# Load order and the engine of the last scale step in the closing block of a two-hop graph attention kernel

## What was changed

In the last block SyncE now issues the load of the node rows and the load of the first-layer rows of each lot one after the other; the other closing block keeps its order. The seven shift-and-scale operations of each lot go from VectorE to GpSimd, which waits for a new semaphore that VectorE's reciprocal raises, and GpSimd raises `n_out`. The operation, its operands and its shapes stay.

```diff
@@ -636,7 +636,7 @@
         e_in = [sem(f"e_in{k}") for k in range(NB // 7)]
         r_in = [sem(f"r_in{k}") for k in range(NB // 7)]
         mix_ok, mixw = sem("mix_ok"), sem("mixw")
-        cen_ok, var_ok, eps_ok, dev_ok = (sem(n) for n in ("cen_ok", "var_ok", "eps_ok", "dev_ok"))
+        cen_ok, var_ok, eps_ok, dev_ok, inv_ok = (sem(n) for n in ("cen_ok", "var_ok", "eps_ok", "dev_ok", "inv_ok"))
         n_tr, nrow, nsq, nsum, nroot, rooted, e_new, T_new, eT_new, m_new, m2_new, m3_new, hi_new, mid_new, p_new, tabw, n_out, y_out = (sem(n) for n in (
             "n_tr", "nrow", "nsq", "nsum", "nroot", "rooted", "e_new", "T_new", "eT_new", "m_new", "m2_new", "m3_new", "hi_new", "mid_new", "p_new", "tabw", "n_out", "y_out"))
         hop_n = sem("hop_n")
@@ -994,8 +994,11 @@
                     t0 = tab[0].rearrange("(b p) d -> p b d", p=L)
                     for g in range(NS):
                         sp.dma_start(lot(g), tv[:, part(g), :]).then_inc(e_in[g], 16)
-                    for g in range(NS):
-                        sp.dma_start(res[:, part(g), :], t0[:, part(g), :]).then_inc(r_in[g], 16)
+                        if final:
+                            sp.dma_start(res[:, part(g), :], t0[:, part(g), :]).then_inc(r_in[g], 16)
+                    if not final:
+                        for g in range(NS):
+                            sp.dma_start(res[:, part(g), :], t0[:, part(g), :]).then_inc(r_in[g], 16)
                     for g in range(NS):
                         if not final:
                             sp.wait_ge(e_new, g + 1)
@@ -1015,11 +1018,17 @@
                         sp.dma_start(out[(NB - 1) * L:N, :], res[0:N - (NB - 1) * L, NB - 1, :]).then_inc(y_out, 16)
                         sp.wait_ge(y_out, 16 * (NS + 1))
 
-                if not final:
-                    @block.gpsimd
-                    def _(gp):
+                @block.gpsimd
+                def _(gp):
+                    if not final:
                         gp.wait_ge(tabw, 16 * NS)
                         gather_early(gp, 1)
+                    else:
+                        for g in range(NS):
+                            gp.wait_ge(inv_ok, g + 1)
+                            for b in range(g * NG, (g + 1) * NG):
+                                last = nc.gpsimd.tensor_scalar(res[:, b, :], res[:, b, :], st[:, 4, b:b + 1], st[:, 5, b:b + 1], ALU.add, ALU.mult)
+                            last.then_inc(n_out, 1)
 
                 @block.tensor
                 def _(pe):
@@ -1184,10 +1193,7 @@
 
                     def normal(g):
                         dve.wait_ge(dev_ok, g + 1)
-                        link(nc.vector.reciprocal(st[:, 5, part(g)], st[:, 7, part(g)]))
-                        for b in range(g * NG, (g + 1) * NG):
-                            last = nc.vector.tensor_scalar(res[:, b, :], res[:, b, :], st[:, 4, b:b + 1], st[:, 5, b:b + 1], ALU.add, ALU.mult)
-                        last.then_inc(n_out, 1)
+                        nc.vector.reciprocal(st[:, 5, part(g)], st[:, 7, part(g)]).then_inc(inv_ok, 1)
 
                     if final:
                         for g in range(NS + 2):
```

## The computation

```python
# N = 12500 nodes, D = 64, 212500 edges; two hops
for _ in range(2):
    emb = hop(emb, head, tail, rel_e, W, N)      # attention over the edges, segment sums, + emb
    norm = max(||emb||, 1e-12);  emb = emb / norm
    res = 0.5 * res + emb
y = x + res
out = (y - mean(y)) / sqrt(var(y) + 1e-5)        # layer normalisation over D
```

## Baseline

| what | us |
|---|---|
| median of 3 runs (lowest, highest) | 5495.37 (5487.6, 5495.88) |
| profiled execution: span | 5497.0 |
| VectorE busy, whole span | 4065.0 (74%) |
| GpSimd busy, whole span | 3357.5 (61%) |
| closing block, first load issued | 5393.40 |
| busy from 5430 to 5440: VectorE, ScalarE, GpSimd | 9.32, 6.99, 0.00 |
| node-row loads, issue to landing, median | 4.7 |
| first-layer-row loads, issue to landing, median | 4.8 |

### Profiler output for the unedited kernel

One profiled execution on the slowest core, in us unless ns is written; L12 is line 12 of the kernel. 1 busy time (PEld: TensorE's weight loads), 2 busy tenths in 40 slices (PEclk: granted clock), 3 DMA queues, 4 the chain that ended last, 5 costly groups with the idle time before them and its releaser, 6 DMA issues. The chain is left out here.

```text
span 5497.0 us, 102617 instructions
## 1 busy us (share of the span) xinstructions
PE 3011.6 (55%) x23513; PEld 2363.7 (43%) x23525; DVE 4065.0 (74%) x14407; ACT 1348.8 (25%) x4964; POOL 3357.5 (61%) x3535
## 2 busy tenths in 40 slices
PE   4331114565666666666665676665665666566562
PEld 1221013454544444455554445444444544444451
DVE  9999996677676777777676657767777676777777
ACT  3442222221212122121212432121211212121125
POOL 0000007777777777777777267777777777777770
PEclk9655556777777777777777667777776777777675
DMA  3000003222222222222222522222222222222223
GB/s 66 0 0 0 0 4 89 55 55 53 52 55 55 55 55 51 55 54 55 55 55 51 99 62 55 55 55 55 55 55 54 52 55 55 55 54 55 53 49 71
DMA packets 260902, 276.45 MB, mean 50 GB/s; under 512 B 166869, under 2 KB 175285, under 8 KB 260526
## 3 DMA queue, kind: packets, MB, share of 16 engines
q0 software_dynamic: 112640, 115.57, 10.8%
q1 hardware_dynamic: 147886, 157.55, 9.8%
HBM read 256.78 MB, written 16.09 MB: 50 GB/s over the span
## 5 line engine op out<-in xcount | busy, mean ns | idle before, releaser
L769 POOL DMA_INDIRECT G<-rows,ixs x3456 | 3281.7, 950 | 1072.1 <-issue 1023.2
L939 DVE SCALAR_TENSOR_TENSOR acc<-acc,aS,psY 65x128 f32 x3520 | 1206.4, 343 | 817.1 <-PE psY L833 557.9
L784 PE MATMUL psX<-PT,oht 128*128 x3532 | 946.6, 268 | 1182.8 <-DVE logit L898 1042.1
L833 PE MATMUL psY<-G,wr 128*65 128x128 f32 x7040 | 1287.4, 314 | 182.5 <-DVE acc L939 163.3
L898 DVE CUSTOM_DVE_ANT_0 junk<-psX,G 128x192 f32<-128x192 f32 x3520 | 1157.3, 346 | 221.9 <-DMA G<-rows,ixs 178.7
L784 PEld LDWEIGHTS psX<-PT,oht 128*128 128x128 bf16 x3532 | 410.4, 116 | 1476.5 <-issue 1462.3
L833 PEld LDWEIGHTS psY<-G,wr 128*65 128x65 f32 x7040 | 896.5, 163 | 272.9 <-issue 237.1
L787 PE MATMUL psX<-v2lo,oht 128*128 128x128 bf16 x3532 | 958.4, 271 | 0.0
L786 PE MATMUL psX<-v,oht 128*128 128x128 bf16 x3532 | 956.5, 271 | 0.0
L785 PE MATMUL psX<-PTlo,oht 128*128 x3532 | 934.7, 265 | 0.1
L862 ACT ACTIVATE wr<-G,wS 128x64 f32<-128x64 f32 x3520 | 862.9, 334 | 0.0
(11 more groups left out here) (176 smaller groups left out, 2281.2 us busy)
## 6 DMA issues: line engine op xcount, KB each, us to landing
tb<-types_lin SPq DMA_DIRECT2D x222, 512.0 KB
G<-rows,ixs POOLq DMA_INDIRECT x3520, 2.4
G<-rows SPq DMA_DIRECT2D x28, 224.0 KB, 4.7
res<-rows SPq DMA_DIRECT2D x28, 224.0 KB, 4.8
mt<-marks_d SPq DMA_DIRECT2D x110, 48.1 KB
rows<-G SPq DMA_DIRECT2D x2, 1568.0 KB, 12.4
rows<-G SPq DMA_DIRECT2D x14, 224.0 KB, 3.6
rows<-res SPq DMA_DIRECT2D x14, 224.0 KB, 4.3
```

The costliest lines, as they stand in the source:

```text
L769: nc.gpsimd.indirect_dma_start(G[:, p, u, L:L + D], None, tab[hop], bass.IndirectOffsetOnAxis(ap=ixs[:, p, u:u + 1], axis=0)).then_inc(gat ...
L784: nc.tensor.matmul(x[:, 0:L], piece, PT[:, bass.ds(first, L)], start=True, stop=False)
L833: nc.tensor.matmul(psY[:, v % 8, :], wr[:, v // 16, v % 16, :], G[:, pq, v, 0:L], start=True, stop=True).then_inc(y_ok, 1)
L939: nc.vector.scalar_tensor_tensor(spot, spot, aS[:, pq, v:v + 1], psY[:, v % 8, :], ALU.mult, ALU.add).then_inc(acc_ok, 1)
```

## On the chip

Change in run time: -0.28%.

| | before | after |
|---|---|---|
| whole kernel, median of 13 runs each, us | 5490.28 | 5477.43 |
| lowest and highest, us | 5485.54, 5496.07 | 5473.29, 5481.57 |
| profiled execution: span, us | 5497.0 | 5475.0 |
| last block, first load issued to end of span, us | 103.6 | 85.1 |
| VectorE busy, GpSimd busy, whole span, us | 4065.0, 3357.5 | 4045.0, 3400.3 |

The ratio of after to before is 0.9972, with a 95% interval from 0.9964 to 0.9979. That is 11.5 to 19.8 us of 5490.28. (The kernel before had a median of 5495.37 us in its first 3 runs and 5490.28 us over these 13. The quotient of the two medians alone would be 0.9977, which lies in the interval; the ratio with its interval is the number to go by.)

A forecast was written before the change was run, and what follows sets the result against it. VectorE was taken to pace the last block except for its starting wait, then a ring through ScalarE. 8.9 + 11.2 - 0.7 - 0.7 = 18.7 us off 5495.4 gave about 5476.5 us, range 5467 to 5485.

The forecast's parts named there:

- The start: Last block, lot 0: VectorE's 8.91 us idle wait for first-layer rows goes once their load is issued second; 8.9 us off.
- The steps: Last block, mean of lot 1 to lot 12: each of 11 steps falls from 5.99 to about 4.97 us; 11.2 us off.
- the ring: Last block's steps: mean, ScalarE's squared deviations, next lot's root, VectorE's unit scale, mixing, reduction, mean limit a step to 4.97 us.
- Work at the same time on GpSimd and VectorE: Last block: some slowing where both engines work at once costs perhaps 0.7 us.
- The tail: Last lot's seven operations, exposed on GpSimd: about 2.1 us against 1.65, with the handover 0.7 us more.
- The sum: Whole kernel: 8.9 + 11.2 - 0.7 - 0.7 = 18.7 us off, from 5495.4 to about 5476.5 us.
- The way to a slower kernel: Last block: GpSimd becomes the pace, 98 operations at 1 us each ending at 5509; kernel about 5510 us; chance 3%.
- The milder fear: Part of the gain lost, by GpSimd operations of 0.5 us or by run spread of 8 us; called more likely.

## Review

### Why the prediction was right, and which steps missed

The main cause of the measured gain: the last block fell from 103.6 to 85.1 us, 18.5 us, in two nearly equal halves. One is a wait of 8.9 us of VectorE for the first-layer rows of lot 0, which the alternating loads remove. The other is VectorE's share of each later step: with 1.65 us of its work on GpSimd, a step falls from 5.99 to 5.05 us, and not further, since VectorE and ScalarE then wait for each other in turn; 1.0 us is given back behind the last lot. With the new order alone the block took 94.1 us, with GpSimd alone 94.0 us, and each of these kernels ran at 0.9984 of the time before; both together ran at 0.9972.

Point by point:

- The start. Forecast: 8.9 us, since VectorE waited 8.91 us for a load queued behind 14 others. Measured from the first load to the mean of lot 0: 19.89 us before, 10.68 after, 9.2 us less. Right. The 0.3 us beyond the forecast are in the first node-row load, which VectorE could use 4.19 us after its issue instead of 4.52; in the five other kernels of this study it was 3.86 to 4.75 us, so this is probably spread and not the change. No later lot waited for a load: a pair came about every 2.1 us as forecast, and a step takes 5.05.
- The steps. Forecast: not the 1.65 us that leave VectorE, but 1.02 us a step, because a ring takes over at 4.97 us: mean, squared deviations on ScalarE, root, unit scale, mixing, reduction, mean. The length was read from the last step before the change, where VectorE had no new lot to gather. Right as to the mechanism: in the changed kernel VectorE waited 12.1 us in all for ScalarE's squared deviations, and 2.0 us before; and with one of seven squared deviations then taken from ScalarE, and VectorE's work left alone, the step fell from 5.05 to 4.67 us. (The root runs on ScalarE at the same time as a small VectorE operation that waits for the same squared deviations, so the traces do not tell which of the two stands in the ring.) The 5.99 us are a mean: ten of the 11 steps before took 5.95 to 5.97 us and one 6.31. The long one came again with the new order alone and is gone with GpSimd at work, which is 0.3 us of the gain; its cause was not traced.
- Work at the same time on GpSimd and VectorE. Forecast: perhaps 0.7 us in all, with no row behind it. Measured: 5.05 instead of 4.97 us a step, 0.9 us over 11 steps. GpSimd's operation took 807 to 848 ns instead of 392 where it met a VectorE operation with two inputs in SBUF, and the last one of a lot then made VectorE's mixing take 0.70 instead of 0.62 us. With six operations on GpSimd and one on VectorE, the mixing was back at 0.63 and the step at 4.98 us. The Trainium skill's page "SBUF — State Buffer", in "SBUF: two separate sides", states that GpSimd and a VectorE operation with two SBUF inputs take one port pair in turn, each for a whole instruction. The trace agrees for GpSimd, which lost up to 0.46 us to operations of 0.64 us. For VectorE it agrees only in part: its mixing lost 0.08 us, although the GpSimd operation that it met ended 0.23 us after it had started; why it lost less than that, no run shows.
- The tail. Forecast: 0.7 us more, from seven GpSimd operations in 2.1 us and the handover. This term was mis-sized: it was 1.0 us (8.89 against 7.88 us from the last mean to the end). Seven operations took 2.61 us, 0.37 us apart, near the top of the estimate of 0.2 to 0.4 us. Against the 1.65 us before that is 0.96 us more, where the forecast had 0.45; the handover cost 0.07 us (0.31 us from the start of the reciprocal to the first operation, and 0.24 before), where the forecast had the other 0.25. With the last lot back on VectorE it was 7.90 us. The Trainium skill's "GPSIMD Engine Reference", in "Engine selection", calls one-input elementwise work on GpSimd roughly line-rate. At this small size the runs differ from that: 0.37 us each on GpSimd against 0.235 us on VectorE.
- The sum. Forecast: 18.7 us; in the block it was 18.5: 9.2 of the start, 10.3 of the steps, less 1.0 of the tail. The terms' misses, 0.3 too little at the start against 0.2 too little for the overlap and 0.3 for the tail, nearly cancel. The whole time, 5477.43 us, lies 0.9 us from the 5476.5 forecast. That closeness is partly luck: the medians of 13 runs each differ by 12.85 us and not by 18.7, and the forecast started from a median of 3 runs, 5495.37 us, that 13 runs put at 5490.28. The ratio's interval, 11.5 to 19.8 us, holds the block's 18.5 us.
- The way to a slower kernel, GpSimd as the pace at 1 us an operation, was far off: at 3.52 us of each 5.05 it had 1.53 us left. The milder fear, operations of 0.5 us that cost some 8 us, had the duration right, 493 ns in the mean, but not the price: overlap and tail together cost 1.9 us.

What stays open: the block began at moments from 5387.35 to 5394.49 us in the profiled executions of this study. These 7.1 us are of the size of the spread in the whole time (8.3 us over the 13 runs after, 10.5 over the 13 before) and probably most of it; what makes it was not tried.

### What to carry to other kernels

When work is to leave the engine that sets the pace, look in the trace of the kernel before for a step in which that engine had less to do: its length is the next limit, and here it said 4.97 us where taking off the moved work would have said 5.99 - 1.65 = 4.3. Loads in a queue belong in the order in which their lots are used, and it is worth looking at the first use of each. Where the engine that takes over the work is slower at it, the last lot is better left where it was, as nothing hides the slower operations there; that alone was 1.0 us here.

### What the runs showed of the hardware

- GpSimd's tensor_scalar on 128x64 f32 with two scalars from SBUF takes 392 ns, one every 373 ns when alone; VectorE's takes 308 ns, one every 235 ns.
- A GpSimd operation on SBUF that meets a VectorE operation with two SBUF inputs is stretched from 392 to 807 or 848 ns. VectorE's operation is stretched by 0.02 to 0.08 us.
- Beside a VectorE operation of the same length that reads one input from PSUM and one from SBUF (0.62 us, from 5416.31 in the changed kernel), GpSimd's operations stayed at 392 ns.
- What the overlap costs hangs on the phase. With the old load order and GpSimd, the mixing took 0.63 us in some steps and 0.70 in others, and the steps were 4.98 or 5.07 us; with the new order nearly all were 5.05.
